# A recurrent product with 112 moving columns in place of 16

## What was changed

`gs` grows from 16 to 112 columns for each of its two buffers and is cleared whole once at the start; VectorE writes columns 0 to 15 as before, so that columns 16 to 111 stay zero. The recurrent product takes all 112 columns and adds them onto 112 columns of the bank, from the step's own 16 on. The semaphores are as they were.

```diff
+GW = 7 * B
...
-        gs = sb("gs", [P, 2, B])
+        gs = sb("gs", [P, 2, GW])
...
                     pe.wait_ge(gs_ok, n + 1)
-                    mm(bank[j % 2][:, k * B:(k + 1) * B], W("AT"), gs[:, n % 2, :], start=False, stop=False).then_inc(u_ok, 1)
+                    mm(bank[j % 2][:, k * B:k * B + GW], W("AT"), gs[:, n % 2, :], start=False, stop=False).then_inc(u_ok, 1)
...
-            v.memset(gs[:, 0, :], 0.0).then_inc(gs_ok, 1)
+            v.memset(gs[:], 0.0).then_inc(gs_ok, 1)
...
-                    v.tensor_tensor(gs[:, (t + 1) % 2, :], gate[:, m % 3, n * B:(n + 1) * B],
+                    v.tensor_tensor(gs[:, (t + 1) % 2, 0:B], gate[:, m % 3, n * B:(n + 1) * B],
                                     sT[:, t * B:(t + 1) * B], ALU.mult).then_inc(gs_ok, 1)
```

## The computation

```python
def step(carry, xs):
    r, state = carry
    qt, kt, vt = xs
    r = decay * r + kt * vt
    retained = (qt * r).reshape(B, D)
    inp = retained @ Wi.T + bi
    gate = jax.nn.sigmoid(inp @ Wg.T + bg)
    blended = gate * state + (1.0 - gate) * inp
    state = jnp.tanh(blended @ A.T + inp @ Bm.T)
    out = state @ Wo.T + bo
    return ((r, state), out)
...
x = x + _L0_xattn_ref(_layernorm(x, axis=-1), ctx_1024, ctx_1024, ...)
x = x + _L0_ffn_ref(...)      # 24 experts, the best 2 of each token
x = x + _L1_xattn_ref(...)    # attention over the context
x = x + _L1_ffn_ref(...)      # attention over the heads, then 8 experts
```

## The kernel as it stood

| | before |
|---|---|
| median of 3 runs | 516.61 us |
| the profiled execution | 514.63 us, span 513.0 us |
| TensorE matmul busy over the span | 440.0 us (86%) |
| VectorE busy | 327.8 us (64%) |
| ScalarE busy | 243.0 us (47%) |
| recurrent product | 256 records for 128 products, 75.4 us busy |
| `gs` on VectorE | 127 instructions, 24.0 us busy |
| mean granted clock over the span | 0.961 |

### One profiled run, no edit

The page is one execution under the profiler, slowest core; times in us unless marked ns, Lnnn a source line. Parts: engine busy times, 40 slices in busy tenths (PEclk is TensorE's granted clock), DMA queues, the critical chain, the costliest instruction groups (busy, mean ns, idle before and its releaser), DMA issues.

```text
span 513.0 us, 9767 instructions
## 1 busy us (share of the span) xinstructions
PE 440.0 (86%) x2597; PEld 358.7 (70%) x2597; DVE 327.8 (64%) x1216; ACT 243.0 (47%) x924; POOL 221.1 (43%) x296
## 2 busy tenths in 40 slices
PE   0789999999986488999999934888999899999992
PEld 0568888888875258999999922567667677677761
DVE  5435666666655749556566632579897898777731
ACT  2122222222221064565555625566677667775672
POOL 1102153443334764100000038769898886664532
PEclk9999999999999999999999975589999999999997
DMA  7699300000000134422222211000000000000000
GB/s 231 223 412 408 117 27 21 21 22 21 27 21 27 62 109 110 140 78 62 64 66 70 58 40 27 22 17 21 11 18 16 19 20 12 6 8 7 16 12 16
DMA packets 31445, 34.44 MB, mean 67 GB/s; under 512 B 4986, under 2 KB 25792, under 8 KB 31264
## 3 DMA queue, kind: packets, MB, share of 16 engines
q1 hardware_dynamic: 27392, 25.47, 15.1%
q0 software_dynamic: 2992, 6.63, 4.2%
q10 hardware_dynamic: 1008, 1.72, 1.1%
HBM read 24.40 MB, written 9.41 MB: 66 GB/s over the span
## 4 chain that ended last, share of the span: by engine, by line
PE 69%; POOL 9%; issue 7%; DVE 6%; ACT 4%; DMA 2%; ACTq 0%; POOLq 0%; DVEq 0%
PE bank L640 60%; PE bank L760 7%; DMA ctxT<-in_ctxT 1%; POOL wx L425 1%; POOL wx L407 1%; POOL wx L413 1%; PE bank L719 1%; POOL wx L422 1%; DVE wx L1202 1%; POOL x L431 1%; DVE wx L1198 1%; POOL lists L375 1%; PE bank L682 1%; POOL wx L441 1%; ACT sT L478 1%
## 5 line engine op out<-in xcount | busy, mean ns | idle before, releaser
L760 PE MATMUL bank<-ident,wx 128*128 128x128 f32 x608 | 84.3, 280 | 18.5 <-ACT wx L570 11.2
L760 PEld LDWEIGHTS bank<-ident,wx 128*128 128x128 f32 x608 | 72.3, 144 | 37.9 <-issue 23.0
L516 ACT ACTIVATE rT<-bank,wbuf 128x128 f32<-128x128 f32 x220 | 62.7, 369 | 47.5 <-PE bank L640 47.5
L640 PEld LDWEIGHTS bank<-gs,wpk 128*128 128x128 f32 x256 | 64.5, 313 | 22.2 <-DVE gs L937 22.2
L640 PE MATMUL bank<-gs,wpk 128*128 128x16 f32 x256 | 75.4, 375 | 5.2 <-DVE gs L937 5.2
L478 ACT ACTIVATE sT<-bank 128x16 f32<-128x16 f32 x128 | 23.5, 183 | 106.4 <-PE bank L640 106.3
L640 PE MATMUL bank<-tiles_a,wbuf 128*128 128x128 f32 x440 | 59.3, 278 | 4.7 <-issue 4.4
L640 PE MATMUL bank<-wbuf,rT 128*128 128x128 f32 x440 | 58.3, 276 | 1.3 <-ACT rT L516 1.3
L640 PEld LDWEIGHTS bank<-tiles_a,wbuf 128*128 128x128 f32 x440 | 53.4, 192 | 7.5 <-issue 4.4
L937 DVE TENSOR_TENSOR gs<-gate,sT 128x16 f32<-128x16 f32 x127 | 24.0, 189 | 53.5 <-ACT sT L478 52.0
L407 POOL DMA_INDIRECT wx<-said,rowD x16 | 15.9, 993 | 91.7 <-DMA said<-tiles_a 89.2
(11 more groups left out here) (215 smaller groups left out, 847.4 us busy)
## 6 DMA issues: line engine op xcount, KB each, us to landing
wx<-in_wx SPq DMA_DIRECT2D x1, 12336.0 KB, 35.4
tiles_a<-lists SPq DMA_DIRECT2D x55, 64.0 KB, 1.8
said<-tiles_a SPq DMA_DIRECT2D x55, 64.0 KB, 1.7
wx<-in_b SPq DMA_DIRECT2D x1, 1536.0 KB, 39.7
lists<-zeros POOLq DMA_DIRECT2D x20, 64.0 KB, 1.9
ctxT<-in_ctxT ACTq DMA_DIRECT2D x4, 256.0 KB, 7.0
x<-in_x SPq DMA_DIRECT2D x4, 256.0 KB, 9.3
res_dram<-x SPq DMA_DIRECT2D x16, 64.0 KB, 1.5
```

The lines of the kernel that those rows point to most:

```text
L516: ins = s.activation(hT[:, j % 2, tcol(c)], bank[2 + j % 2][:, tcol(c)], ACT.Gelu, bias=wbuf[:, j % 3, W_B1 + c:W_B1 + c + 1])
L640: return nc.tensor.matmul(o, l, r, start=start, stop=stop, skip_group_check=True)
L760: return nc.tensor.matmul(o, i, ident[:], start=start, stop=True, is_transpose=True, skip_group_check=True)
```

## Expected

The prediction took the recurrence to be bound by a chain across three engines, with the wider product paid in each of 128 steps: 516.6 + 22 - 1, about 537 us, range 528 to 541.

## Measured

New time over old: 1.0386, so slower.

The kernel with the 112-column product took 536.72 us (median of 4 runs, 534.62 to 538.17) against 516.92 us before: 19.8 us more, a ratio of 1.0386 with a 95% interval of 1.0343 to 1.043. The profiled execution took 534.62 us, its span is 533.0 us.

A forecast was written before the change was run, and what follows sets the result against it.

The forecast's parts named there:

- The chain: Recurrence, 128 steps: product, tanh and gate product in sequence, about 1.1 us a step; whatever the product grows by lies on the path.
- The size: Recurrent product: 0.20 to 0.21 us for 112 more columns, so 0.17 to 0.18 for 96; about 22 us over 128 steps.
- What hides: Recurrence steps where TensorE's other products already delay the next recurrent one: part may be hidden, 1 us taken off.
- The clock: Recurrence: granted clock already 1.00, its upper level of 2.4 GHz, so no clock to win; no time in the sum.
- wider products can win no clock there: Recurrence: with the granted clock already at its upper level, wider products gain nothing; later stages are only shifted.
- That all 96 columns might hide: Recurrent product: columns stream during second-pass weight load and result drain, tanh starts as now, 516.6 us; chance within 0.5%: 0.05.
- That the first pass's columns hide and the second's do not: Recurrent product: only the second pass's columns are paid, half of the growth, about 527 us; no chance of its own given.

## Afterwards

### Why the prediction was right, and the clock that it had wrong

The measured 536.7 us are the 537 us that were forecast (the terms add up to 537.6), and the range of 528 to 541 held it. One statement on the way was wrong, and that it did no harm was luck.

**The chain.** The prediction said that each step is a ring of product, tanh and gate product, so that whatever the product grows by is paid 128 times. That held. With 112 columns the pair of matmul records grew by 0.16 us and the step by 0.16 us; the recurrence grew by 19.5 of the 19.8 us. With the product back at 16 columns and all else of the change in place the kernel took 516.0 us beside 515.2. This is the main cause of the loss: 96 columns more in a product whose end every step awaits, 0.16 us each time.

**The size.** The price was taken from a 128-column product with an idle engine ahead of it: 0.20 to 0.21 us for 112 columns more, hence 0.17 to 0.18 for 96, 22 us in all. Measured were 0.16 us in seven steps of eight, 20.5 us if all 128 had paid it, so the term was about 1.5 us too large. Part of it is rounding: the narrow product was read as 0.60 us, and most of them take 0.61, which gives 0.19 us for 112 columns and 0.16 for 96.

**What hides.** 1 us was taken off for steps in which other products of TensorE already delay the next recurrent one. It was mainly one step of eight, which grew by 0.12 in place of 0.16 us: 16 x 0.04 is 0.6 us.

**The clock.** The step that failed is the sentence "The granted clock is already 1.00, its upper level of 2.4 GHz, in the stage". The recurrence runs at the lower level, 1.2 GHz, in the kernel before and in the one after. A kernel with 240 columns showed both levels in one recurrence: weight loads of 0.30 us a pair at a granted clock of 1.00, of 0.50 us at 0.50. The kernel before has loads of 0.50 us in a stretch whose row says 1.00, and its trace holds no clock record ahead of 182.52 us, 20 us behind the recurrence: the 1.00 stands where nothing was recorded, and the mean granted clock of 0.961 over its span is too high for the same reason. When a second product off the chain streamed 224 more columns of zeros a step, the same 16-column step fell from 1.09 to 0.88 us and the kernel from 515.5 to 499.5 us. So "wider products can win no clock there" was wrong as a rule: 112 columns did not win it, 240 did. The number survived because its price came from a product just ahead of the recurrence, whose loads take 0.50 us too, the same level:

```profile
15.50 0.50 PEld L640 LDWEIGHTS bank<-tiles_a,wpk 128*128 128x128 f32 x2 [0.82 <-ACT tiles_a L485]
```

The product was chosen for its shape and the idle engine ahead of it, not for its clock, so this was luck. The Trainium skill, "TensorE: Matmul & The Clock Gate", section "What's actually happening", says that the default state is the throttled one and that activity releases it, between 1.2 and 2.4 GHz; the traces agree with both levels, and by that rule the reading of 1.00 ahead of any change of level should have been doubted. The same page's section "Seeing it yourself" says that on trn2 the gate's events in a trace have been seen to be unreliable. These traces do not bear that out: around the records of 182.52 us in the kernel before and of 21.26 and 164.62 us with 240 columns the loads change with the record, and what misleads is the stretch ahead of the first one.

**The rivals in the prediction.** That all 96 columns might hide, with 516.6 us, fell: 48 columns cost 9.5 us and 96 cost 19.8. That the first pass's columns hide and the second's do not was priced at 527 us. The runs fit that mechanism, but not its price. The slope is 1.67 ns a column, two cycles of 1.2 GHz, up to 112 columns; beyond, from 112 to 240 columns at 1.2 GHz, it is 3.1 ns, and a side product widened from 128 to 224 columns cost 0.28 us where one pass alone would cost 0.16. So, by this account, one pass is paid below some 125 to 150 columns and both above. The prediction halved the price for one pass; at 1.2 GHz one pass alone costs the whole 0.16 us. At 2.4 GHz the same 96 columns cost 0.08 us a step (0.96 us with 112 columns awaited and 128 behind them, 0.88 us with 16 and 224), an estimate of 10 us in all: half of the measured loss hangs on the clock. The Trainium skill, "FP8 and Floating Point Precision", section "TensorE Precision Notes", counts four passes for a true f32 product; two records of two cycles a column agree with it.

**What stays open.** Why 240 columns raised the clock and 112 did not was not measured: with 16, 64 and 112 columns, and with two side products of 224 columns in a tile, the loads stayed at 0.50 us; with 240 in all they fell. That the first pass hides under the second's load is inferred from widths, since no run took that load away. The starts of the second records do not show it: they come 0.23, 0.27 and 0.35 us after the first with 16, 64 and 112 columns, and so move with the width where the first pass should be hidden.

### What to carry to other kernels

In a ring of dependent small products the width of the awaited product is paid at every turn, even for columns of zeros; columns that only serve to keep TensorE busy belong in a product behind the one that is awaited. Read TensorE's clock from the durations of equal weight loads as well as from the clock row, above all ahead of the trace's first change of level. Take a price from rows whose weight loads take as long as those of the stretch in question, since it then carries the clock with it.

### What the runs showed of the hardware that was not expected

- The granted clock reads 1.00 in the recurrence of the kernel before, where a pair of f32 weight loads takes 0.50 us; in the run with 240 columns such a pair takes 0.30 us at 1.00 and 0.50 us at 0.50. In the kernel before the single loads shorten only in the next stage, with the first clock record at 182.52 us:

```profile
181.74 0.33 PEld L640 LDWEIGHTS bank<-ctxT,wpk 128*128 128x128 f32 x1 [0.52 <-issue]
182.56 0.19 PEld L640 LDWEIGHTS bank<-ctxT,wpk 128*128 128x128 f32 x1 [0.49 <-issue]
```

- More useless work made the kernel faster: 224 columns of zeros a step, off the chain, took it from 515.5 to 499.5 us (0.9669, 0.9624 to 0.9714).
- The time is not monotone in the width of the awaited product: 515 to 517 us with 16 columns, 524.7 with 64, 536.7 with 112, 523.3 with 240, where the level changes.
- From the start of the weight load to tanh it takes 0.64, 0.80 and 1.20 us for 16, 112 and 240 columns at 1.2 GHz, and 0.44, 0.51 and 0.71 us at 2.4 GHz. Each added stretch of columns costs about half at the upper level (0.16 and 0.40 us against 0.07 and 0.20 us).
- With 240 columns the lower level came back in the recurrence's last four full steps (1.65 to 1.74 us each, from 164.76 us). Ahead of it the recurrent products ran on as before, but the side products thinned out: TensorE's matmuls were busy 2.83 of the 4.60 us from 160.00 to 164.60 us, against 32.95 of the 40 us from 40 us on, and no gap between them was over 0.48 us. No run here shows what set it off.
